# Transformer block with self and cross attention: the order of one GpSimd step, and row maxima taken two chunks at a time

**Trace summary.** One profiled execution on the slowest core, in us unless ns is written; L12 is line 12 of the kernel. 1 busy time (PEld: TensorE's weight loads), 2 busy tenths in 40 slices (PEclk: granted clock), 3 DMA queues, 4 the chain that ended last, 5 costly groups with the idle time before them and its releaser, 6 DMA issues.

```text
span 493.5 us, 7871 instructions; the slowest of 8 cores (491.6 to 493.5 us)
## 1 busy us (share of the span) xinstructions
PE 481.0 (97%) x2800; PEld 395.4 (80%) x2800; DVE 375.6 (76%) x645; ACT 317.8 (64%) x461; POOL 145.9 (30%) x207
## 2 busy tenths in 40 slices
PE   7899998999999999999999999999999999999997
PEld 7799997977787778777878777777877787877776
DVE  3698887778978778787878787888878787878354
ACT  3577885755666756666566666676666656666663
POOL 4459986554502230303020114112010101011011
PEclk9999998999999999999999999999999999999999
DMA  7950004200000000000000000000000000000000
GB/s 172 194 99 3 1 2 101 65 3 0 1 0 2 0 1 0 1 1 1 1 1 0 1 0 2 1 1 0 0 1 0 2 1 1 0 1 0 1 1 23
DMA packets 10066, 8.47 MB, mean 17 GB/s; under 512 B 5868, under 2 KB 9068, under 8 KB 10028
## 3 DMA queue, kind: packets, MB, share of 16 engines
q1 hardware_dynamic: 9596, 7.83, 7.9%
q10 hardware_dynamic: 432, 0.14, 0.2%
HBM read 7.71 MB, written 0.26 MB: 16 GB/s over the span
## 4 chain that ended last, share of the span: by engine, by line
PE 87%; issue 4%; POOL 3%; DVE 3%; ACT 2%; DMA 1%; POOLq 0%; DVEq 0%; ACTq 0%
PE psS L392 10%; PE psO L500 10%; PE psO L507 10%; PE psO L502 9%; PE psB L465 5%; PE psB L463 5%; PE psB L462 5%; PE psA L465 5%; PE psA L463 5%; PE psA L462 5%; PE psM L531 3%; PE psB L531 2%; PE psA L426 2%; PE psM L367 1%; PE psM L371 1%
## 5 line engine op out<-in xcount | busy, mean ns | idle before, releaser
L974 DVE TENSOR_REDUCE mx<-psS 128x1 f32<-128x402 f32 x256 | 137.7, 569 | 45.9 <-PE psS L392 45.5
L1016 DVE TENSOR_TENSOR PL<-Pf,PH 128x1024 fp32r<-128x1024 f32 (+1 forms) x123 | 149.0, 1211 | 19.7 <-ACT PH L835 18.1
L1417 POOL TENSOR_TENSOR xacc<-osum,xacc 128x256 f32<-128x256 f32 x30 | 30.1, 1003 | 278.1 <-ACT osum L821 160.6
L833 ACT ACTIVATE Pf<-psB 128x1024 f32<-128x1024 f32 (+1 forms) x56 | 54.0, 964 | 54.6 <-PE psB L465 54.3
L833 ACT ACTIVATE Pf<-psA 128x1024 f32<-128x1024 f32 (+1 forms) x56 | 54.0, 965 | 52.0 <-PE psA L465 51.8
L500 PE MATMUL psO<-PH,cvH 128*97 128x512 f32 (+1 forms) x208 | 85.8, 412 | 0.5 <-ACT osb L842 0.5
L502 PE MATMUL psO<-PH,cvL 128*96 128x512 f32 (+1 forms) x208 | 81.9, 394 | 0.0
L392 PE MATMUL psS<-cTH,qH 96*128 96x402 f32 x256 | 74.6, 352 | 1.3 <-issue 0.9
L507 PE MATMUL psO<-PL,cvH 128*97 128x512 f32 (+1 forms) x208 | 66.4, 394 | 0.0
L392 PEld LDWEIGHTS psS<-cTH,qH 96*128 96x128 f32 x256 | 47.9, 189 | 16.1 <-issue 2.1
L835 ACT ACTIVATE PH<-psA 128x1024 fp32r<-128x1024 f32 (+1 forms) x56 | 53.6, 957 | 0.0
(11 more groups left out here) (181 smaller groups left out, 859.5 us busy)
## 6 DMA issues: line engine op xcount, KB each, us to landing
cT_in<-in_ctxT SPq DMA_DIRECT2D x2, 600.4 KB
c_in<-in_ctxN SPq DMA_DIRECT2D x2, 576.0 KB
wvo<-in_wo SPq DMA_DIRECT2D x1, 512.0 KB, 12.7
raw_b<-in_wqT SPq DMA_DIRECT2D x2, 256.0 KB, 9.6
raw_a<-in_wo SPq DMA_DIRECT2D x2, 256.0 KB, 6.4
wqk<-in_wp SPq DMA_DIRECT2D x1, 512.0 KB, 3.7
wqk<-in_wq SPq DMA_DIRECT2D x1, 384.0 KB, 6.3
wqk<-in_wk SPq DMA_DIRECT2D x1, 384.0 KB, 8.0
```

Of the source, the lines that this page charges most:

```text
L833: nc.scalar.activation(Pf[b][0:rows, 0:w], src, ACT.Exp).then_inc(f.exp_done, 1)
L974: nc.vector.tensor_reduce(mx[:, f.chunks[c][0], i:i + 1], psS[:, c % 2 * BANK:c % 2 * BANK + SW], AX.X, ALU.max).then_inc(f.s_used, 1)
L1016: nc.vector.tensor_tensor(PL[b][0:rows, 0:w], Pf[b][0:rows, 0:w], f32(PH[b][0:rows, 0:w]), ALU.subtract).then_inc(f.pl_rdy, 1)
L1417: nc.gpsimd.tensor_tensor(xacc[par][:, :, :], osum[hh][:, :, :], xacc[par][:, :, :], ALU.add).then_inc(f.add_done, 1)
```

**Old kernel.**

| | before |
|---|---|
| median of 3 runs | 495.13 us (494.93 to 496.26) |
| profiled execution: time / span of its slowest core | 495.39 / 493.5 us |
| spans of the eight cores | 491.6 to 493.5 us |
| mean granted TensorE clock of the cores | 0.996 to 1.000 |
| busy in the slowest core (core 6): TensorE, VectorE, ScalarE, GpSimd | 481.0, 375.6, 317.8, 145.9 us |
| chain that ended last: TensorE, issue, GpSimd, VectorE | 87%, 4%, 3%, 3% |
| VectorE maximum of one chunk (402 columns), count, mean | 256, 569 ns |
| VectorE maximum of a self step (1,024 columns), count, mean | 16, 1224 ns |

**Computes.**

```python
h = _ln(x, g1, be1);  x = _attn(h, h, Wq1, Wk1, Wv1, Wo1, bo1) + x        # self, 256 x 256
h = _ln(x, g2, be2);  x = _attn(h, context, Wq2, Wk2, Wv2, Wo2, bo2) + x  # cross, 256 x 1601
h = _ln(x, g3, be3);  y = h @ Wp + bp
a, gate = (y[..., :FF_HID], y[..., FF_HID:])
x = a * gelu(gate, approximate=False) @ W2 + b2 + x
# x: (16, 256, 128), context: (16, 1601, 96), 16 heads of 64, FF_HID = 512, all float32
# _attn: softmax(q k^T / 8) v per head, then @ Wo + bo
```

**Modification.** In self step 10 GpSimd computes the reciprocal deviation (`norm_factor`) after the low part and the product sum, where it computed it before both. Step 2, which does the same for the second sequence of the self stage, stays as it is. And for the first cross step's early maxima, VectorE takes the two chunks of a place in one instruction over both banks, after it has waited for both; it counts 2 on the semaphore where two instructions counted 1 each. TensorE's program is unchanged.

```diff
             def early_maxima(s, where):
 
-                for c in early_max.get((s, where), ()):
-                    row_max(f2, 0, c)
+                if (s, where) not in early_max:
+                    return
+                c = early_max[s, where][0]
+                q, i = f2.chunks[c][0], c % SC
+                dve.wait_ge(f2.s_ps, c + 2)
+                nc.vector.tensor_reduce(mx[:, q, i:i + 2],
+                                        psS[:, :].rearrange("p (i k) -> p i k", i=2)[:, :, 0:SW],
+                                        AX.X, ALU.max).then_inc(f2.s_used, 2)
@@ self_step of GpSimd
-                if normed_in(s):
+                if s == TURNED - 1:
                     norm_factor(*normed_in(s))
                 if s == PREP2 + 1:
                     stage_q(f2, 0)
...
                     p_low(f, s)
                 if s >= 2:
                     add_product(f, s - 2, e, (s - 2) // NP % 2)
+                if s == PREP2:
+                    norm_factor(*normed_in(s))
                 if s == TURNED + 1:
```

**Effect.** About level: a run takes 0.49% less time than it did.

| | before | after |
|---|---|---|
| median of 6 runs | 495.29 us | 493.25 us |
| ratio (interval of 95%) | | 0.9951 (0.9935 to 0.9967) |
| profiled span of the slowest core | 493.5 us | 491.1 us |
| mean granted TensorE clock of the cores, profiled execution | 0.996 to 1.000 | 1.000 on all |

What follows compares the result with a forecast made beforehand. The prediction took TensorE (97% busy) to bound the kernel. From 495.1 us it took 3.3 us for the removed wait and clock dip and added 0.3 us for the paired maxima: 492.1 us, range 491.0 to 493.6.

Steps and rivals of the forecast that it cites:

- Who was late, and the order on GpSimd: Self step 10: the low part, put before the reciprocal deviation, ends before the variance at 77.22; the reciprocal stays near 77.3.
- VectorE's normalisation: Self stage, step 10: 2.52 us beside the low part, should shrink towards 0.9 and free the next row maxima early enough.
- What the wait was worth: TensorE's 1.98 us wait for step 10's low part: without it and the clock dip, 9.21 - 5.90 = 3.3 us gained.
- The maxima: Paired early maxima: 0.99 us for 1.06, but starting about 0.2 us later and holding both banks; 0.3 us lost over eight pairs.
- The rival of the prediction: Reciprocal and transposes about 2 us later, eight pairs at 0.3 us each, 2.4 us lost: 496.5 us; chance of slower 0.03.

**Why the prediction was right on the move and short on the maxima.**

**The main cause.** The kernel became 0.5% faster (493.25 us against 495.29, ratio 0.9951, interval 0.9935 to 0.9967) because TensorE no longer waits 1.98 us in self step 11 for the low part of step 10, and its clock no longer falls after that wait: the step went from 9.21 to 5.88 us. The wait is gone because GpSimd computes the low part ahead of the reciprocal deviation. With that move alone the kernel took 492.01 us, ratio 0.9932. The paired maxima worked against it: with them alone the kernel took 496.46 us beside 495.44, and they lengthened the tail of the self stage by 1.3 us wherever they were used.

**Who was late, and the order on GpSimd: right.** The prediction said that the low part stood behind the reciprocal deviation, which waited 3.29 us for VectorE's variance, and that run first it would fit into this idle time without pushing the reciprocal back. In the profile after, the low part and the product sum end just before the variance comes, GpSimd waits 0.20 us for it instead of 3.29, and TensorE's values of step 10 start without idle time. VectorE's normalisation, 2.52 us beside the low part, took 1.07 us, where 0.9 had been said. Before, the first of its two instructions took 1826 ns, beside the low part of GpSimd (77.97 to 80.32 us), against a median of 464 ns over the eight of this line:

```profile
L1067 DVE TENSOR_SCALAR xn<-x_all,mv,rstd x8: 342/464/1826, 6.1 to 127.7; 128x128 f32<-128x128 f32 x8
...
78.58 2.52 DVE L1067 TENSOR_SCALAR xn<-x_all,mv,rstd 128x128 f32<-128x128 f32 x2
```

The Trainium skill (SBUF — State Buffer, "Who interferes with whom") says that this kind of VectorE instruction can run in a mode that needs a port pair shared with GpSimd, and that whoever issues first then holds the pair for its whole instruction while the other is blocked. The trace agrees: the low part had started first, and the slow instruction ended at 80.40 us, 0.08 us after it.

**What the wait was worth: right, and more than the wait.** The prediction took the step's length from the same sequence in step 3, which has no such wait, 5.90 against 9.21 us, and so counted 3.3 us for a wait of 1.98 us. Measured: 5.88 us, a gain of 3.33 us. The rest is the clock. Before, on core 6, the granted clock of TensorE stood at 1.00 through the wait and at 0.50, the lower of its two levels (1.2 GHz), in the microsecond from 81.40:

```profile
75.95:80.40 4.45, 2.54 (x34) 2.21 (x30) 4.06 (x9) 2.80 (x4) 3.10 (x3) 1.00 0.81 168
81.40:82.40 1.00, 1.00 (x7) 1.00 (x6) 0.76 (x3) 0.45 (x2) 0.86 (x2) 0.50 0.00 0
```

On core 3 of the same execution the same wait was followed by no fall, and the step took 7.64 us:

```profile
75.99:83.63 7.64, 5.66 (x62) 5.17 (x58) 6.89 (x15) 4.63 (x9) 5.93 (x8) 1.00 0.50 103
```

So of the 3.33 us, 9.21 - 7.64 = 1.57 us were clock and 7.64 - 5.88 = 1.76 us were the wait. The 1.76 us are less than the wait of 1.98 us, since a short wait for VectorE (L996) now shows in front of the transposes; step 3 has it too, 0.21 us long, so that it was in the 5.90 us. The kernel after:

```profile
80.41 0.44 PE L541 MATMUL psS<-ident,xn 128*128 128x128 f32 x2 [0.20 <-DVE mR L996]
```

That TensorE's idling brings the fall on, and not something else at that time, was shown by filling the wait with matmuls of zeros: 7.64 us on every core, and 494.10 us beside 495.73. The slowest core of eight sets the time, and seven of the eight had the fall, so nearly the whole 3.3 us counted.

**The maxima: the sign right, the size four times too small.** The prediction gave 0.3 us for them; measured are 1.2 us (1.27 in the tail, less 0.07 in step 14). The whole times agree with that but are coarser: between the kernel with both parts and the one with the move alone it is 493.25 - 492.01 = 1.24 us by the medians and 0.9 us by the ratios, 0.9951 and 0.9932, whose intervals overlap. This is the term that was mis-sized, and by it the sum came to 492.1 where 493.25 was measured, inside the stated range of 491.0 to 493.6. The reduction's own length was as said: 0.99 us for 804 columns in place of 1.06 us for two of 402. The step that failed treated the pairing as a delay of 0.2 us in some of the pairs. What it did is to end the alternation of the two banks. With single reductions TensorE writes one bank while VectorE reads the other, and four reductions follow each other in 2.23 us. With the pair, VectorE waits for both matmuls and TensorE for both banks: about 0.72 us from the first matmul to the reduction, 1.0 us of reduction and 0.14 us back make a loop of 1.86 us. From the first to the last of the six pairs' matmuls in the tail it is 8.10 us before (103.74 to 111.84) and 9.27 us after (100.19 to 109.46), which is 1.17 of the 1.27 us. The loop sets the pace in the first four of these five rounds, 7.42 us where it was 6.24 us; the fifth is filled by TensorE's own matmuls, and took 1.86 us before as well (109.98 to 111.84). The idle time in the loop is on both sides (up to 0.87 us in front of a reduction, up to 0.55 us in front of a pair of matmuls), so TensorE's busy time in the tail was the same (10.88 against 10.97 us) while the tail grew.

The two halves of this were tried one at a time. With two reductions that only start late the tail was 11.74 us, with two that only free their banks together 12.11 us, against 11.52 us with neither and 12.79 us with the pair: +0.22, +0.59 and +1.27 us. As long as one half is missing, some of TensorE's writing still runs beside VectorE's reading. The sequence of the halves in the full effect (0.46 us more than their sum) was not taken apart further.

On why a bank cannot be written while its reduction runs: the Trainium skill (PSUM — Partial Sum Buffer, "PSUM bank collisions raise a hardware error") says that the chip does not arbitrate a matmul writing a bank that another engine reads, and asks for a semaphore per bank. No run here shows that, since all of them keep the semaphores.

**The rival of the prediction** put the reciprocal and the transposes 2 us later and charged 0.3 us for each of the eight pairs. The first half did not come about: the reciprocal kept its place, and step 11 was 5.88 us. The second, 2.4 us in all, was too high, as the 0.3 us of the forecast were too low: measured are 1.2 us.

**What to carry to other kernels.**

A wait of TensorE is to be priced by the length of the same stretch elsewhere in the kernel without that wait, not by the wait itself: here 2 us of it cost 3.3 us, as the clock fell after it. In a program whose steps run one after the other on their engine, what is ready goes ahead of what still waits for its input, if it fits into the idle time.

Two instructions that alternate between two buffers are not to be merged into one over both where the producer is waiting for them: the merged one was 0.07 us shorter and made the loop of producer and consumer serial, at 1.86 us a round. Before such a merge, look whether the consumer's next instruction has idle time before it that ends with the producer, and the producer's with the consumer; if both do, the buffers' release is what counts, not the instruction's length.

**What the runs showed of the hardware.**

TensorE's granted clock fell after a wait of 1.98 us, but not everywhere: on seven of eight cores in the profile before, on six of eight with the maxima alone (cores 1 and 6 took 7.64 and 7.63 us for the step, the others 9.00 to 9.22), with the same wait of 1.98 to 1.99 us on all sixteen. With zeros multiplied in the wait, so that 0.42 to 0.43 us of it were left, it fell there on none. The Trainium skill (TensorE: Matmul & The Clock Gate, "What's actually happening") says that the chip's observation of activity runs freely, independent of the kernel's start, so that the point of a change varies; the difference between cores with the same instructions and the same wait agrees with this.
